# The last five token tiles in a new order, with gelu read piece by piece from PSUM, eight PSUM banks and halved transposes

### What does this kernel compute?

```python
def _quant_act(x):            # EPS = 1e-5
    scale = 127.0 / jnp.clip(jnp.max(jnp.abs(x), axis=-1, keepdims=True), EPS, None)
    return jnp.clip(jnp.round(x * scale), -128.0, 127.0) / scale
def _quant_weight(w):
    s = jnp.clip(jnp.mean(jnp.abs(w)), EPS, None)
    return jnp.clip(jnp.round(w / s), -1.0, 1.0) * s
def _bitlinear(x, w):
    return jnp.einsum('bsi,oi->bso', _quant_act(x), _quant_weight(w))

# attention: 16 heads of 64, 4 groups of keys and values, layer norm on q and k
attn = softmax(q @ k.T / 8);  out = (attn @ v) @ Wout
x = x + attention(layernorm(x))
y = layernorm(x)                                 # over the 1024 columns
h = gelu(_bitlinear(y, w1))                      # 1024 -> 4096, exact gelu
x = x + _bitlinear(h, w2)                        # 4096 -> 1024
```

### What was edited?

For the tiles from 27 on (DIRECT), the copy F1E, the two-half GEL and the HM are replaced: ScalarE applies gelu to each piece of 512 columns straight out of PSUM, with the scale in the same instruction (GP), and VectorE takes each piece's maximum (HX). A table is now loaded only when another one is needed. After the last attention block the products take turns over all eight PSUM banks, not two. The order of the jobs of tiles 27 to 31 is written out anew. HTD is issued as two halves, each as soon as its half of HQ is there, for all 32 tiles; F2 waits for the second half at its fifth group of matmuls. The transposed operand of the last tiles alternates between HT and P.

```diff
 
 
-SLOTS = {"SG": 6, "LK": 8, "LX": 4, "LAO": 2, "OUT": 4, "SPL": 4}
+SLOTS = {"SG": 6, "LK": 8, "LX": 4, "LAO": 2, "OUT": 4, "SPL": 4, "HTD": 2}
...
+TAIL_BANKS = tuple(range(8))
+DIRECT = 27
 PE_JOBS = ("XT", "KV", "KT", "Q", "QT", "WO", "F1", "F2", "WS")
 
...
+        self.before = {}
+        self.held = {}
+        self.banks = STEADY_BANKS
+        self.turn = 0
...
         if kind in PE_JOBS:
-            self.bank[(kind, *ix)] = len(self.bank)
+            k = self.banks[self.turn % len(self.banks)]
+            self.turn += 1
+            self.bank[(kind, *ix)] = k
+            self.before[(kind, *ix)] = self.held.get(k)
+            self.held[k] = (kind, *ix)
...
+        if T >= DIRECT:
+            put("act", "GP", T, n)
+            at(1, "dve", "HX", T, n)
+            if n == 7:
+                for h in (0, 1):
+                    at(1 + h, "dve", "HQ", T, h)
+            return
...
-    def htd(T):
-        pl.need("HQ", T, 1)
-        put("sp", "HTD", T)
+    def htd(T, h):
+        pl.need("HQ", T, h)
+        put("sp", "HTD", T, h)
+
+    def htd2(T):
+        return [(0.0, htd, T, 0), (0.0, htd, T, 1)]
...
-        if p:
+        if 0 < p < NB:
             for T in range(*TILES[p]):
...
-                    if T == NT - 1:
-                        jobs += F2(T - 1)[:14] + [(0.0, htd, T)] + F2(T - 1)[14:]
-                    else:
-                        jobs += F2(T - 1)[:8] + tail + F2(T - 1)[8:]
-                if T + 1 < NT:
-                    jobs += [(0.0, htd, T)]
-            if p == NB:
-                jobs += F2(NT - 1)
+                    jobs += F2(T - 1)[:8] + tail + F2(T - 1)[8:]
+                jobs += htd2(T)
+        if p == NB:
+            jobs += [(0.0, lao, 28), (0.0, lao, 29)] + F1(27) + F2(26)[:10] + htd2(27) + F2(26)[10:]
+            jobs += WO(28) + F2(27)[:10] + [(0.0, ytd, 28)] + F2(27)[10:] + WO(29) + F1(28)
+            jobs += [(0.0, lao, 30)] + WO(30) + [(0.0, ytd, 29)] + F1(29)[:10] + htd2(28) + F1(29)[10:]
+            jobs += F2(28)[:8] + [(0.0, lao, 31), (0.0, ytd, 30)] + F2(28)[8:12] + htd2(29) + F2(28)[12:]
+            jobs += WO(31) + F1(30)
+            jobs += F2(29)[:8] + [(0.0, ytd, 31)] + F2(29)[8:12] + htd2(30) + F2(29)[12:] + F1(31)
+            jobs += F2(30)[:6] + htd2(31) + F2(30)[6:] + F2(31)
...
+                if p == NB:
+                    pl.held.update({2: ("S", 1022), 3: ("S", 1022), 4: ("S", 1023), 5: ("S", 1023),
+                                    6: ("PV", 63), 7: ("PV", 63)})
+                    pl.banks = TAIL_BANKS
+                    pl.turn %= len(STEADY_BANKS)
...
     def bank(dt, *job):
-        k = pl.bank[job] % 2
-        return PA[:, 512 * k:512 * k + 512] if dt == F32 else \
-            PA.bitcast(dt)[:, 1024 * k:1024 * k + 1024]
-
-    CONSUMER = {"XT": "XTE", "KV": "KVE", "KT": "KTE", "Q": "QE", "QT": "QTE", "WO": "WOE",
+        k = pl.bank[job]
+        area, k = (PA, k) if k < 2 else (PSf, k - 2) if k < 6 else (PV, k - 6)
+        return area[:, 512 * k:512 * k + 512] if dt == F32 else \
+            area.bitcast(dt)[:, 1024 * k:1024 * k + 1024]
+
+    CONSUMER = {"S": "EXP", "PV": "NRM", "XT": "XTE", "KV": "KVE", "KT": "KTE", "Q": "QE", "QT": "QTE", "WO": "WOE",
                 "F1": "F1E", "F2": "F2E", "WS": "WSE"}
-    by_bank = {n: job for job, n in pl.bank.items()}
+
+    def consumer(kind, *ix):
+
+        if kind == "F1" and ix[0] >= DIRECT:
+            return ("GP", *ix)
+        return (CONSUMER[kind], *ix)
...
             elif kind == "HTD":
-                T, = ix
-                sp.wait_ge("HQ", T, 1)
-                if T == NT - 1:
+                T, h = ix
+                sp.wait_ge("HQ", T, h)
+                if T == DIRECT:
                     sp.wait_ge("PV", 128 * NB - 1)
+                elif T > DIRECT:
+                    sp.wait_ge("F2", T - 2, 1)
                 elif T >= 1:
                     sp.wait_ge("F2", T - 1, 1)
                 else:
                     sp.wait_ge("WT", 1, 15)
-                q.dma_start_transpose(out=HTc[T == NT - 1], in_=HQB).then_inc(sems["HTD"], 16)
+                q.dma_start_transpose(out=HTc[T >= DIRECT and T % 2][:, 16 * h:16 * h + 16],
+                                      in_=HQB[:, 2048 * h:2048 * h + 2048]).then_inc(sems[f"HTD{h}"], 16)
...
-            n = pl.bank[(kind, *ix)]
-            if n >= 2:
-                was, *wix = by_bank[n - 2]
-                pe.wait_ge(CONSUMER[was], *wix)
+            was = pl.before[(kind, *ix)]
+            if was is not None:
+                pe.wait_ge(*consumer(*was))
...
                     free("F2", T, h)
-                    pe.wait_ge("HTD", T)
+                    pe.wait_ge("HTD", T, 0)
                     pe.wait_ge("WT", 1, 15)
+                if k == 4:
+                    pe.wait_ge("HTD", T, 1)
                 o = bank(F32, "F2", T, h)
                 for c in range(4 * k, 4 * k + 4):
-                    ins = q.matmul(out=o, lhsT=HTc[T == NT - 1][:, c], rhs=W2[:, c, 512 * h:512 * h + 512],
+                    ins = q.matmul(out=o, lhsT=HTc[T >= DIRECT and T % 2][:, c], rhs=W2[:, c, 512 * h:512 * h + 512],
...
+        def use(name):
+
+            if table[0] != name:
+                q.preload_act_table_set(name)
+                table[0] = name
+
+        use(TABLES)
...
+            elif kind == "GP":
+                T, n = ix
+                use("gelu_and_others")
+                act.wait_ge("F1", T, n)
+                act.wait_ge("YQ", T)
+                act.wait_ge("HQ", T - 1, n // 4)
+                q.activation(out=H[:, 512 * n:512 * n + 512], in_=bank(F32, "F1", T, n), func=AF.Gelu,
+                             scale=c1[:, T:T + 1]).then_inc(sems["GP"], 1)
...
                 o = r3[:, T:T + 1]
+                use(TABLES)
                 then(q.activation(out=o, in_=mv3[:, 2 * T + 1:2 * T + 2], func=AF.Ln, bias=cst[:, 2:3]))
...
+            elif kind == "HX":
+                T, n = ix
+                dve.wait_ge("GP", T, n)
+                q.tensor_reduce(out=hmx[:, n:n + 1], in_=H[:, 512 * n:512 * n + 512], axis=AX.X, op=OP.max,
+                                apply_absolute_value=True).then_inc(sems["HX"], 1)
...
+                    if T >= DIRECT:
+                        dve.wait_ge("HX", T, 7)
+                        then(q.tensor_reduce(out=tmp[:, 4:5], in_=hmx[:, 0:4], axis=AX.X, op=OP.max))
+                        then(q.tensor_reduce(out=tmp[:, 5:6], in_=hmx[:, 4:8], axis=AX.X, op=OP.max))
+                    else:
+                        dve.wait_ge("HM", T, 1)
...
-                    dve.wait_ge("HTD", T - 1)
+                    dve.wait_ge("HTD", T - 1, h)
```

More of the change, by code:

```diff
@@ L36 @@
           68: (12,), 69: (13,), 70: (14,), 71: (15,)}
+STEADY_BANKS = (0, 1)
+TAIL_BANKS = tuple(range(8))
+DIRECT = 27
 PE_JOBS = ("XT", "KV", "KT", "Q", "QT", "WO", "F1", "F2", "WS")
@@ L594, in build_program @@
     gsum = col("gsum", 8)
+    hmx = gsum
     nbnd = col("nbnd", 1)
@@ L615, in build_program @@
     tmp = col("tmp", 8)
-    PS = es.enter_context(nc.psum_tensor("PS", [128, 2 * 1024], F32))[:].rearrange("p (k w) -> p k w", w=1024)
+    PSf = es.enter_context(nc.psum_tensor("PS", [128, 2 * 1024], F32))[:]
+    PS = PSf.rearrange("p (k w) -> p k w", w=1024)
     PV = es.enter_context(nc.psum_tensor("PV", [128, 1024], F32))[:]
@@ L936, in then @@
             q.wait_ge(aseq, seq[0])
-        q.preload_act_table_set(TABLES)
+        table = [None]
+        def use(name):
[3 more added lines that the diff above has]
+        use(TABLES)
         act.wait_ge("ONES", 0)
@@ L953, in _ @@
                 if h == 0:
-                    q.preload_act_table_set("gelu_and_others")
+                    use("gelu_and_others")
                     act.wait_ge("F1E", T, 7)
@@ L958, in _ @@
                 if h == 1:
-                    q.preload_act_table_set(TABLES)
+                    use(TABLES)
+            elif kind == "GP":
+                T, n = ix
+                use("gelu_and_others")
+                act.wait_ge("F1", T, n)
[3 more added lines that the diff above has]
+                             scale=c1[:, T:T + 1]).then_inc(sems["GP"], 1)
             elif kind == "BNA":
                 act.wait_ge("BND", 0)
-                q.preload_act_table_set("sqrt_and_others")
+                use("sqrt_and_others")
                 q.activation(out=gsum[:, 6:8], in_=gsum[:, 1:3], func=AF.Sqrt).then_inc(sems["BNA"], 1)
-                q.preload_act_table_set(TABLES)
+                use(TABLES)
             elif kind == "RX":
@@ L1276, in _ @@
                 if h == 0:
-                    dve.wait_ge("HM", T, 1)
+                    a = tmp[:, 4:5]
+                    if T >= DIRECT:
[4 more added lines that the diff above has]
+                        dve.wait_ge("HM", T, 1)
                     dve.wait_ge("WSE", 1)
-                    a = tmp[:, 4:5]
```

### What does the profiler show before the change?

One profiled execution on the slowest core, in us unless ns is written; L12 is line 12 of the kernel. 1 busy time (PEld: TensorE's weight loads), 2 busy tenths in 40 slices (PEclk: granted clock), 3 DMA queues, 4 the chain that ended last, 5 costly groups with the idle time before them and its releaser, 6 DMA issues.

```text
span 2102.5 us, 42482 instructions; the slowest of 8 cores (2092.6 to 2102.5 us)
## 1 busy us (share of the span) xinstructions
PE 1861.9 (89%) x16196; PEld 867.5 (41%) x16196; DVE 1139.9 (54%) x1725; ACT 1414.9 (67%) x1466; POOL 127.1 (6%) x109
## 2 busy tenths in 40 slices
PE   3645687689899999999999999999999999998997
PEld 2222344244444444444444444444444444443343
DVE  5445776574455554555355545554464554445663
ACT  6456887477777777677777777777777777772120
POOL 0420122010000000010001000100010000000000
PEclk9776899799999999999999999999999999998999
DMA  9399776642133323332331233232333222223422
GB/s 302 118 308 337 255 246 202 200 152 65 46 71 111 91 46 76 106 91 51 75 107 56 66 63 96 75 70 47 95 87 96 46 71 56 51 46 86 86 48 63
DMA packets 235430, 229.47 MB, mean 109 GB/s; under 512 B 203360, under 2 KB 203616, under 8 KB 227168
## 3 DMA queue, kind: packets, MB, share of 16 engines
q1 hardware_dynamic: 235232, 226.76, 39.5%
HBM read 139.70 MB, written 36.70 MB: 84 GB/s over the span
## 4 chain that ended last, share of the span: by engine, by line
PE 62%; ACT 11%; DVE 11%; issue 9%; DMA 5%; POOL 1%; SPq 1%; DVEq 0%; ACTq 0%; POOLq 0%
PE PA L902 16%; PE PA L914 14%; PE PS L795 10%; PE PV L811 9%; ACT P L949 5%; PE PA L867 5%; PE PA L889 5%; DMA X<-x 2%; ACT H L957 2%; PE PA L837 2%; ACT L959 1%; DVE s_tmp L1272 1%; DMA H<-w1t 1%; DVE XC L1237 1%; ACT HQ L979 1%
## 5 line engine op out<-in xcount | busy, mean ns | idle before, releaser
L949 ACT ACTIVATE P<-PS,s_nbnd 128x1024 bf16<-128x1024 f32 x1024 | 1077.4, 1111 | 368.4 <-PE PS L795 367.0
L902 PE MATMUL PA<-W,YB 128*128 128x512 fp8e4 x2048 | 513.0, 381 | 7.8 <-DVE H L1265 7.6
L914 PE MATMUL PA<-W,HT 128*128 128x512 fp8e4 x1984 | 478.5, 380 | 0.0
L795 PE MATMUL PS<-QB,K 64*128 64x512 bf16 x2048 | 338.8, 391 | 80.4 <-ACT P L949 76.8
L811 PEld LDWEIGHTS PV<-V,P 128*128 128x128 bf16 x8192 | 321.5, 99 | 143.7 <-issue 40.2
L1265 DVE TENSOR_SCALAR H<-PA,s_c 128x512 f32<-128x512 f32 x256 | 191.0, 749 | 331.4 <-PE PA L902 331.3
L811 PE MATMUL PV<-V,P 128*128 128x65 bf16 x8192 | 341.5, 195 | 16.0 <-DVE AO L1106 15.5
L902 PEld LDWEIGHTS PA<-W,YB 128*128 128x128 bf16 x2048 | 170.9, 98 | 237.5 <-issue 90.4
L914 PEld LDWEIGHTS PA<-W,HT 128*128 128x128 bf16 x1984 | 172.3, 98 | 221.1 <-issue 54.9
L795 PEld LDWEIGHTS PS<-QB,K 64*128 64x128 bf16 x2048 | 72.4, 94 | 306.6 <-issue 301.3
L957 ACT ACTIVATE H<-H 128x2048 f32<-128x2048 f32 x64 | 118.7, 1902 | 79.7 <-DVE H L1265 79.5
(11 more groups left out here) (117 smaller groups left out, 1132.9 us busy)
## 6 DMA issues: line engine op xcount, KB each, us to landing
X<-x SPq DMA_DIRECT2D x56, 512.0 KB, 5.5
W<-w1t SPq DMA_DIRECT2D x18, 1024.0 KB, 11.7
W<-w2t SPq DMA_DIRECT2D x16, 1024.0 KB, 15.7
y<-X SPq DMA_DIRECT2D x32, 512.0 KB, 3.0
WR<-scr_wo SPq DMA_DIRECT2D x7, 2048.0 KB, 9.2
WR<-scr_wq SPq DMA_DIRECT2D x6, 2048.0 KB, 11.9
H<-w1t SPq DMA_DIRECT2D x8, 1024.0 KB, 15.0
scr_ao<-AO SPq DMA_DIRECT2D x8, 1024.0 KB, 6.4
```

What stands on the lines that cost most here:

```text
L795: ins = q.matmul(out=PS[:, i % 2, 512 * r:512 * r + 512], lhsT=K[64 * r:64 * r + 64, s, pr, 128 * kt:128 * kt + 128], rhs=QBc[p % 2][64 * ...
L902: ins = q.matmul(out=o, lhsT=YT[:, c], rhs=W1[:, c, 512 * n:512 * n + 512], start=(c == 0), stop=(c == 7))
L914: ins = q.matmul(out=o, lhsT=HTc[T == NT - 1][:, c], rhs=W2[:, c, 512 * h:512 * h + 512], start=(c == 0), stop=(c == 31))
L949: q.activation(out=P[:, i % 4], in_=PS[:, i % 2], func=AF.Exp, bias=nbnd[:, 0:1], scale=0.125).then_inc(sems["EXP"], 1)
```

### How long did it take before?

| what | value |
|---|---|
| median of 3 runs | 2104.99 us (2102.78 to 2107.83) |
| the profiled execution, its time | 2104.03 us |
| its span, slowest core (core 1) | 2102.5 us |
| spans of the other cores | 2092.6 to 2098.4 us |
| mean granted TensorE clock of the cores | 0.958 to 0.960 |
| TensorE (PE) busy | 1861.9 us, 89% |
| ScalarE (ACT) busy | 1414.9 us, 67% |
| VectorE (DVE) busy | 1139.9 us, 54% |
| gelu of 128 x 2048 (L957), x64 | mean 1902 ns |
| maximum of 128 x 2048 (L1272), x64 | mean 2278 ns |
| exponential of 128 x 1024 out of PSUM (L949), x1024 | mean 1111 ns |

### Did it help?

Change in run time: -1.6%.

The kernel went from 2106.05 us to 2072.32 us (medians), a ratio of 0.984 with a 95% interval of 0.9825 to 0.9855.

A forecast was written before the change was run, and what follows sets the result against it. After the last attention block TensorE's own order was taken as the bound, waiting for transposed operands and freed banks. Of 32.1 us in waits and slow matmuls, 3 us were left: 2105 - 29 = 2076 us, range 2070 to 2087 us.

The forecast's parts named there:

- What could be won: After the last attention block: 202.7 us less 166.7 us for 763 full-clock matmuls and 3.9 us leaves 32.1 us, nearly all recoverable.
- 3 us left for small waits: End of the kernel: 3 us allowed for small remaining waits, so 29 us are taken off 2105 us.
- The last hidden transpose: Before the last product: 8.39 us wait goes; first half estimated 10 us after the last first-layer matmul, under the covering 13.98 us.
- The 0.6 us for a piece of gelu: After the last first-layer matmul: one piece of gelu remains, estimated at 0.6 us, before its maximum, quantizing and half transposes.
- Halved transposes in the tiles before the end count nothing: Tiles before the end: halved transposes cover no wait there, so nothing is counted for them.
- The way to the other side, chains held up by table switches and VectorE's fixed order: End tiles: four normalization chains, about 11.5 us each, return to the path, 46 us against 32, near 2119 us; 0.04 slower.

### Why was the prediction right?

The main cause: after the last attention product TensorE no longer waits for banks and transposed operands, and so keeps its full clock. From the start of the last attention products to the last addition the eight cores took 199.4 us at the median before and 167.3 us after, and on the slowest core of each the granted clock rose from 0.94 to 1.00; that is 32.1 of the 33.7 us gained. On the core that the forecast was worked out on, 34.1 us went: 23.8 us of waits and some 10 us of slow matmuls behind them.

Point by point:

- **What could be won.** The forecast counted 763 matmuls at full clock (166.7 us) in a stretch of 202.7 us and 3.9 us behind the last one, so 32.1 us of waits and of slow matmuls. Right in kind, for each core now runs at the pace of the matmuls, but 2 us too low: the rows of 64 matmuls that it took as 13.98 us each overlap, the next one starts after 13.81 us, and so the 763 need 164.6 us. Counted from the start of the last attention products, that core went from 201.4 to 167.3 us, 34.1 us less and not 32.1. That the median of the eight cores fell by just 32.1 us is luck.
- **3 us left for small waits.** This term was mis-sized: no wait of TensorE is left, on every core the stretch is 167.3 us. 2105 us less the full 32.1 gives 2072.9 us; the measured time is 2072.32 us and the forecast was 2076, so this term is most of the 3.7 us between them.
- **The last hidden transpose.** An estimate of 10 us from the last first-layer matmul to the first half of the operand, under the 13.98 us of the product that covers it. The half was issued 5.6 us after that matmul (2043.86 against about 2038.2 us) and the transposes of the end land 4.6 us after issue at the median, so about 10.2 us. The 0.6 us for a piece of gelu was measured as 0.69. The Trainium skill, ScalarE: Activation LUTs, section What ACT_TABLE_LOAD costs, gives about 280 ns plus 0.833 ns per element for an activation with one operand of one value per partition; for 512 elements that is an estimate of 0.71 us, and the trace agrees.
- **Halved transposes in the tiles before the end count nothing.** The end stretch started at 1893.7 us before and 1894.2 us after. In the end too they are worth little: with whole transposes in all tiles and the rest of the change the stretch took 0.9 us more.
- **The way to the other side, chains held up by table switches and VectorE's fixed order.** It did not come, because of the releases: each of the two runs with two banks shows a part of it. With the order alone, on two banks, with the copy and gelu by halves and whole transposes, TensorE stood 10.15 us behind VectorE's order and the stretch took 204.5 us, longer than before. With two banks and the rest of the change, gelu stood behind table loads and the stretch took 178.8 us.

What the forecast left open is what each part is worth. Put in one after the other, the eight banks took the stretch from 199.4 to 189.0 us; gelu by pieces and halved transposes took it to 175.2; the new order to 167.3. So 24 of the 32 us come without the new order. That order then removes the 5.4 us wait for the first attention transpose and 2.8 us of slow matmuls behind it. The parts do not add up alone: the order by itself costs 5.1 us, and on top of the others it gives 7.9.

The gelu by pieces seems to act by way of VectorE, whose busy time behind the last attention product fell from 109.15 to 86.56 us on the slowest cores: the eight copies of 0.75 us and two maxima of 2.28 us per tile became eight maxima of 0.69 us, most of them beside the matmuls of the same product. With copy and gelu by halves put back into the changed kernel the stretch took 7.1 us more, and each wait that came back is for something that VectorE does, a copy out of a bank or a quantized operand. No run changes VectorE's load alone, so this is argued and not shown.

### What carries over to other kernels?

Where an engine with a fixed order of work reads TensorE's banks, count the longest run of jobs that can stand in front of that read, and have banks enough to cover it; with two banks some 10 us of normalization, maximum and quantization of other tiles became a 10 us wait. A new order of products is worth trying after the releases are quick: alone it cost 5.1 us here, behind them it gave 7.9. The floor of such a stretch, its matmuls at full clock, was a better forecast than the floor plus a guess for small waits.

### What did the runs show of the hardware?

- The same wait has two prices. With two banks and the rest of the change, the wait of 1.96 us in the first-layer product of tile 28 was followed on core 1 by 32 matmuls in 7.07 us, on core 2 by the same 32 in 8.75 us at a granted clock of 0.80, a stretch that saw both levels (1.2 and 2.4 GHz). Core 2 paid this 1.68 us twice, at the two waits of 1.96 us; that is the difference between the end stretches of the two cores, 177.9 and 181.3 us. Of the other cores three are like core 1, two like core 2, and one paid once. The trace does not show what decides it. The Trainium skill, TensorE: Matmul & The Clock Gate, section A second HAM failure mode: psum-queue depth-cycling, says that short idling between groups of matmuls while cycling through PSUM banks can make the clock fall and rise again; core 2 agrees, core 1 shows that it need not.
- A table load took 1.28 us and the next activation started within 0.02 us of its end (1936.13 + 1.28 against 1937.43). The Trainium skill, ScalarE: Activation LUTs, section What ACT_TABLE_LOAD costs, adds 1.38 us for draining to each switch, 2.66 us in all; no such time is seen here behind a load.
